# A transformer block with routed experts on one core: the stores of the shared expert's rows move from ScalarE's instruction stream to SyncE's

## The chip, the core and the metric

The kernel runs on one core of one Trainium2 chip. The core has five engines, each with its own instruction stream: TensorE (PE; matmuls into the eight PSUM banks), VectorE (DVE), ScalarE (ACT), GpSimd (POOL) and SyncE (SP, which only waits and starts transfers). They meet through semaphores. Transfers are done by 16 DMA engines. SyncE's transfers stand in the profile as queue q1, ScalarE's as q10, GpSimd's indirect ones as q0. The metric is device microseconds of one execution; lower is better.

## What is computed

Two batches of 1024 tokens of width 256 pass one block: a modulated layer norm and linear attention with 8 heads, a residual, a second modulated layer norm, and a feed-forward part with 32 experts, of which each token takes 6 that a router chooses, and a shared expert that every token takes. The part of the reference that matters here:

```
g = jnp.einsum('th,ehm->etm', xf, gate_w)
u = jnp.einsum('th,ehm->etm', xf, up_w)
eo = jnp.einsum('etm,emh->eth', jax.nn.silu(g) * u, down_w)
routed = jnp.einsum('te,eth->th', combine, eo)
shared = jax.nn.silu(xf @ sh_gate_w) * (xf @ sh_up_w) @ sh_down_w
return (routed + shared).reshape(b, s, h)
```

## The kernel before

Tokens are worked on in tiles of 128: 16 tiles, 8 per batch, and a batch is taken in two halves of 4 tiles. Each engine's stream is written out by hand, one function per engine inside `build_block`; what an engine does next is fixed by the order of its code and by semaphores. PSUM banks are handed out by a plan made ahead (`plan`, `plan_hidden`, `plan_rows`). For each bank one semaphore counts how often it was filled and one how often it was drained; `await_result` waits for the first, `await_read` for the second.

The stages are: attention and norm of both batches; the router's choice and, per batch, GpSimd's scatter of each token's row to its 6 experts' segments in the DRAM tensor `pair_rows` (L558, 96 indirect transfers, 6 per tile); the shared expert for both batches; the routed experts, a loop over blocks of 128 rows of `pair_rows`, whose results GpSimd adds into `token_sums` (L585); and the final sum.

The shared expert, half by half (tile numbers t from 0 to 15 over both batches): TensorE computes gate and up for three chunks of 128, 128 and 96 hidden features (`hidden`, L1331, 8 matmul instructions a chunk, 24 a half). ScalarE applies SiLU to a chunk (L703) and VectorE multiplies by up (L1021). Then TensorE multiplies each of the 4 tiles by the down weights (`shared_rows`, L1342, 6 instructions a tile). ScalarE copies a tile's 128x256 result from its bank to one of two buffers, `sh_rows[:, t % 2]` (L712), which drains the bank, and the buffer is stored to `token_sums[0]` (L714). The copy of tile t first waits until the store of tile t - 2 has landed. The banks are planned so that in the first batch the first half's four tiles stand in banks 4, 5, 6, 7, and the second half's third chunk of gate and up takes banks 6 and 7 again. The second half's tiles take turns in banks 4 and 5.

Between the first and the second batch TensorE turns the map of routed blocks (L1383, L1385), which VectorE casts to integers (L1073). SyncE's stream around here is: load the down weights; wait for the dispatch lists (`recs_ready`) and for VectorE's map columns (`mapf_ready`, L439); load the last 8 experts' gate and up weights, four transfers of 704 KB ("late weight loads", L417); wait for the map and for all scattered rows (L442, L443); read the map from SBUF into registers (L365) and load the first four blocks of routed rows (L446). Before its first routed matmul TensorE waits for all banks to be drained and for those rows. GpSimd waits for all 16 stores of the shared rows before its first add into `token_sums`.

Of the kernel before, what the change touches and what calls it, by code (L numbers as in the profile page):

```python
# [9 lines left out]
def build_block(nc, x_in, w_qkv, w_proj, b_proj, w_router, corr_bias, gate_w, up_w, down_w,  # L10
# [9 lines left out]
    B, N, C = x_in.shape  # L20
    T = B * N
    NT = T // P
    TB = NT // B
# [6 lines left out]
    HH = NH // KC  # L30
    VE = HD + 1
    E, _, M = gate_w.shape
    M2 = 2 * M
    KD = M // 2
# [20 lines left out]
    with ctx:  # L55
        def sb(name, shape, dt=f32):
            return ctx.enter_context(nc.sbuf_tensor(name, shape, dt))

        def sem(name):
            return ctx.enter_context(nc.semaphore(name))  # L60
# [18 lines left out]
        sums_v = [a.rearrange("(b p i) c -> p b i c", b=B, p=P) for a in token_sums]  # L79
# [18 lines left out]
        sh_rows = sb("sh_rows", [P, 2, C])  # L98
# [101 lines left out]
        sh_stored = [sem(f"shared_rows_stored{s}") for s in range(2)]  # L200
# [129 lines left out]
        def await_result(eng, key):  # L330
            bank, n = use[key]
            eng.wait_ge(filled[bank], n)
            return banks[bank]
# [4 lines left out]
        def free(key):  # L338
            return drained[use[key][0]]
# [5 lines left out]
        def await_read(eng, key):  # L345

            eng.wait_ge(free(key), use[key][1])

        def wait(eng, s, value):

            if not isinstance(value, int) or value > 0:
                eng.wait_ge(s, value)
# [9 lines left out]
        def load_values(eng, which, section, turn, first):  # L362


            _, values = nc.values_load_multi_w_load_instructions(  # L365
                map_i[0:1, bass.ds(section * MAP_W + 1 + first + R * turn, 2 * R)], engines=(which,),
                min_val=0, max_val=(E - 1, E * SEG - P)[section],
                skip_runtime_bounds_check_because="the map's entries are clamped where they are made")
            return values
# [22 lines left out]
        def _(sp):  # L392
# [21 lines left out]
            def load_gate_up(e0, e1, s):  # L414
                for a, w in enumerate((gate_w, up_w)):
                    for k in range(KC):
                        sp.dma_start(gu_v[:, e0:e1, k, a * M:(a + 1) * M],  # L417
                                     w[e0:e1, k * P:(k + 1) * P, :].rearrange("e p m -> p e m")).then_inc(s, 16)
# [5 lines left out]
            for b in range(B):  # L424
                for g in range(NG):
                    for i in range(GT - 2, GT):
                        await_read(sp, ("proj", b, g * GT + i))
                    t = b * TB + g * GT
# [10 lines left out]
            sp.wait_ge(mapf_ready, 1)  # L439
            load_gate_up(EARLY, E, ld_late)  # L440

            await_read(sp, ("map",))  # L442
            sp.wait_ge(dispatched, 16 * NT * TOPK)  # L443

# [40 lines left out]
            for g in range(NT // OT):  # L485
                t = g * OT
# [121 lines left out]
        def _(act_e):  # L608
# [4 lines left out]
            for g in range(2 * KC):  # L613
                key = ("wT", g)
# [90 lines left out]
            def shared_rows(b, g):  # L705

                for i in range(g * GT, (g + 1) * GT):
                    t = b * TB + i
                    key = ("sd", b, i)
                    ps = await_result(act_e, key)  # L710
                    wait(act_e, sh_stored[t % 2], 16 * (t // 2))
                    nc.scalar.activation(sh_rows[:, t % 2, :], ps[:, 0:C], ACT.Copy).then_inc(free(key), 1)  # L712
                    await_read(act_e, key)
                    act_e.dma_start(sums_v[0][:, b, i, :], sh_rows[:, t % 2, :]).then_inc(sh_stored[t % 2], 16)  # L714

            head(0, 0)
            tiles(0, 0)
# [18 lines left out]
            for b in range(B):  # L736
                for g in range(NG):
                    hidden(b, g)
                    shared_rows(b, g)
# [737 lines left out]
```

## Time and profile before

| | |
|---|---|
| median of 3 runs | 627.73 us (625.88 to 630.47) |
| the profiled execution | 633.14 us, of which the span is 631.4 us |
| PE busy | 483.1 us (77%) |
| POOL busy | 287.8 us (46%) |
| DVE busy | 215.5 us (34%) |
| ACT busy | 180.4 us (29%) |
| DMA queues, share of 16 engines | q1 33.7%, q0 24.2%, q10 1.0% |
| chain that ended last | PE 41%, DMA 19%, issue 14%, DVE 8% |

Times in the rows below are microseconds from the span's start. In a timeline a row gives start, duration, engine, line, operation, result<-operands and, in brackets, how long the engine had been idle and what ended that. "remote" or "another core or an unknown queue" means that the profile finds no instruction whose end explains the release; "issue" is time in which the engine waited for nothing that the profile shows. ACTq and SPq are transfers being issued. Matmuls' ends are modelled.

### The profile page before, as it was taken

What the parts mean: (1) busy time and instruction counts of PE and PEld (TensorE: products, weight loads), DVE (VectorE), ACT (ScalarE), POOL (GpSimd) and SP (SyncE); (2) the same over time, 40 slices, a digit from 0 to 9 for tenths busy, and PEclk for the clock granted to TensorE, in tenths of its full rate; (3) what the DMA queues carried; (4) which work ended last, traced back from release to release, by engine and by line L of the source; (5) the groups of instructions that cost most, each with busy time, mean ns of one, the idle gap of its engine ahead of it and who ended that gap; (6) DMA issues with size and microseconds to landing.
All of it is one profiled execution on the core that took longest, in us unless ns stands there. A gap on an engine that the chain in (4) does not pass through costs nothing.

```text
span 631.4 us, 9407 instructions
## 1 busy us (share of the span) xinstructions
PE 483.1 (77%) x1970; PEld 323.9 (51%) x1971; DVE 215.5 (34%) x738; ACT 180.4 (29%) x529; POOL 287.8 (46%) x257
## 2 busy tenths in 40 slices
PE   4998788865922942299789899999999999999800
PEld 3456554454500621155466566676676766666500
DVE  2636545537315400021122232323233333323227
ACT  2222222111200100022133444444444444435400
POOL 2206100447770777600045555555555555555432
PEclk9798969888675876599789999999999999999865
DMA  8999700124785663321285776566666667767456
GB/s 288 369 327 274 141 33 2 57 85 143 208 264 131 221 233 122 113 63 37 58 202 88 101 103 90 97 94 106 97 107 91 114 88 106 103 89 111 56 154 250
DMA packets 94254, 85.50 MB, mean 135 GB/s; under 512 B 22584, under 2 KB 88602, under 8 KB 94234
## 3 DMA queue, kind: packets, MB, share of 16 engines
q1 hardware_dynamic: 72346, 56.22, 33.7%
q0 software_dynamic: 19584, 26.96, 24.2%
q10 hardware_dynamic: 2304, 2.10, 1.0%
q8 instruction: 8, 0.13, 0.1%
q14 instruction: 12, 0.10, 0.1%
HBM read 45.12 MB, written 41.16 MB: 137 GB/s over the span
## 4 chain that ended last, share of the span: by engine, by line
PE 41%; DMA 19%; issue 14%; DVE 8%; ACTq 5%; another core or an unknown queue 4%; ACT 4%; SPq 2%; POOL 2%; POOLq 0%; DVEq 0%
DMA token_sums<-tok_buf,dest 11%; PE bank L1410 8%; PE bank L1425 6%; PE bank L1232 5%; DMA tok_buf<-pair_rows 5%; PE bank L1342 4%; ACTq L365 4%; PE bank L1331 4%; PE bank L1218 2%; PE bank L1418 2%; PE bank L1134 2%; PE bank L1403 2%; PE bank L1305 1%; ACT tok_buf L765 1%
## 5 line engine op out<-in xcount | busy, mean ns | idle before, releaser
L585 POOL DMA_INDIRECT token_sums<-tok_buf,dest x104 | 162.0, 1558 | 177.8 <-ACT tok_buf L765 81.8
L1410 PE MATMUL bank<-gate_up,tok_buf 128*128 x416 | 145.1, 472 | 8.5 <-DVE tok_buf L1084 5.8
L558 POOL DMA_INDIRECT pair_rows<-XH,rows_i x96 | 94.6, 986 | 77.0 <-DVE rows_i L1007 48.8
L1425 PE MATMUL bank<-down,tok_buf 88*128 x416 | 110.8, 389 | 0.0
L1410 PEld LDWEIGHTS bank<-gate_up,tok_buf 128*128 128x128 f32 x416 | 78.7, 194 | 44.4 <-issue 18.0
L1425 PEld LDWEIGHTS bank<-down,tok_buf 88*128 88x128 f32 x416 | 71.6, 192 | 7.9 <-issue 0.3
L1084 DVE COPY tok_buf<-bank 128x256 f32<-128x256 f32 x104 | 44.2, 425 | 64.0 <-PE bank L1403 62.0
L1342 PE MATMUL bank<-sh_dn,sT 128*128 128x256 f32 (+1 forms) x96 | 29.8, 470 | 40.4 <-issue 23.9
L765 ACT ACTIVATE tok_buf<-bank,tok_buf 128x256 f32<-128x256 f32 x104 | 49.2, 473 | 30.5 <-PE bank L1425 23.5
L747 ACT ACTIVATE tok_buf<-bank 128x176 f32<-128x176 f32 x104 | 33.1, 318 | 85.4 <-issue 43.2
L1094 DVE TENSOR_TENSOR dest<-tok_buf,zeros 128x1 int32<-128x1 int32 x104 | 16.6, 160 | 103.8 <-DMA tok_buf<-pair_rows 101.6
L1090 DVE TENSOR_TENSOR tok_buf<-tok_buf,bank 128x176 f32<-128x176 f32 x104 | 34.4, 331 | 46.9 <-ACT tok_buf L747 45.8
L1342 PEld LDWEIGHTS bank<-sh_dn,sT 128*128 128x128 f32 (+1 forms) x96 | 22.0, 236 | 49.2 <-issue 35.5
L1403 PEld LDWEIGHTS bank<-ident,tok_buf 128*128 128x128 f32 x208 | 27.7, 143 | 37.9 <-issue 28.7
L1403 PE MATMUL bank<-ident,tok_buf 128*128 128x128 f32 x208 | 41.6, 282 | 6.3 <-issue 5.5
L1418 PE MATMUL bank<-ident,tok_buf 128*88 128x128 f32 x208 | 40.8, 278 | 6.2 <-DVE tok_buf L1090 6.0
L1331 PE MATMUL bank<-tok_buf,sh_gu 128*128 128x512 f32 (+1 forms) x96 | 44.7, 624 | 0.0
L753 ACT ACTIVATE tok_buf<-bank 88x256 f32<-88x256 f32 x104 | 39.2, 377 | 5.8 <-PE bank L1418 0.5
L759 ACT ACTIVATE tok_buf<-tok_buf 128x1 f32 x104 | 21.0, 202 | 48.6 <-DMA tok_buf<-pair_rows 46.3
L1232 PE MATMUL bank<-down 128*128 128x512 f32 x64 | 34.2, 673 | 0.0
L712 ACT ACTIVATE sh_rows<-bank 128x256 f32<-128x256 f32 x16 | 6.2, 385 | 88.9 <-PE bank L1342 45.6
L1331 PEld LDWEIGHTS bank<-tok_buf,sh_gu 128*128 128x128 f32 (+1 forms) x96 | 18.3, 193 | 23.6 <-issue 23.5
(152 smaller groups left out, 438.4 us busy)
## 6 DMA issues: line engine op xcount, KB each, us to landing
tok_buf<-pair_rows SPq DMA_DIRECT2D x104, 128.0 KB
gate_up<-in_L_ffn_gate_w SPq DMA_DIRECT2D x8, 704.0 KB, 8.6
gate_up<-in_L_ffn_up_w SPq DMA_DIRECT2D x8, 704.0 KB, 8.5
down<-in_L_ffn_down_w SPq DMA_DIRECT2D x2, 2816.0 KB
pair_rows<-zeros SPq DMA_DIRECT2D x1, 4672.0 KB, 28.1
gate_up<-token_sums SPq DMA_DIRECT2D x16, 256.0 KB, 6.0
XH<-in_L_attn_x SPq DMA_DIRECT2D x4, 512.0 KB, 9.9
token_sums<-zeros SPq DMA_DIRECT2D x1, 2048.0 KB, 10.5
```

The lines of the kernel that those rows point to most:

```text
L558: nc.gpsimd.indirect_dma_start(out=pair_rows, out_offset=bass.IndirectOffsetOnAxis(ap=rows_i[:, t, k:k + 1], axis=0), in_=XH[:, t, :], in_ ...
L585: nc.gpsimd.indirect_dma_start(out=token_sums[c % 2], out_offset=bass.IndirectOffsetOnAxis(ap=dest[:, c:c + 1], axis=0), in_=yw[:, c, :], ...
L753: nc.scalar.activation(aT[0:KD, c % 2, :, :], banks[3][0:KD, 0:2 * P].rearrange("p (m n) -> p m n", m=2), ACT.Copy).then_inc(aT_copied, 1)
L765: nc.scalar.activation(yw[:, c, :], banks[4 + c % 2][:, 0:C], ACT.Copy, scale=pair_weight[:, c:c + 1]).then_inc(y_scaled, 1)
L1084: V.tensor_copy(xT[:, c % 2], banks[0][:, 0:C].rearrange("p (k n) -> p k n", k=KC)).then_inc(xT_copied, 1)
L1232: last = mm(ps[:, :], hT[:, k, a:a + P], wT[:, k, C:3 * C], start=k == 0, stop=k == KC - 1)
L1331: last = mm(ps[0:n, :], sh_gu[:, s, k, a:a + n], h2T[:, b, k, g * W:(g + 1) * W], start=k == 0, stop=k == KC - 1)
L1342: last = mm(ps[:, 0:C], sT[0:n, m, i * P:(i + 1) * P], sh_dn[0:n, m, :], start=m == 0, stop=m == len(SC) - 1)
L1403: last = nc.tensor.transpose(banks[0][:, k * P:(k + 1) * P], xg[:, s, k * P:(k + 1) * P], ident[:, :])
L1410: last = mm(banks[1 + c % 2][:, 0:M2], xT[:, c % 2, k, :], gate_up[:, bass.ds(e * (KC * M2) + k * M2, M2)], start=k == 0, stop=k == KC - 1)
L1418: last = nc.tensor.transpose(banks[3][0:KD, m * P:(m + 1) * P], act[:, c % 2, m * KD:(m + 1) * KD], ident[:, :])
L1425: last = mm(banks[4 + c % 2][:, 0:C], aT[0:KD, c % 2, m, :], down[0:KD, bass.ds(e * C + m * E * C, C)], start=m == 0, stop=m == 1)
```

## The change

The two lines with which ScalarE waits for its own copy and starts the store go. SyncE gets a loop over the 16 tiles that waits until a tile's bank is drained, which the copy does, and starts the same store with the same semaphore. The loop stands behind the late weight loads and ahead of the wait for the map.

```diff
@@ SyncE
             sp.wait_ge(mapf_ready, 1)
             load_gate_up(EARLY, E, ld_late)
 
+
+            for b in range(B):
+                for i in range(TB):
+                    t = b * TB + i
+                    await_read(sp, ("sd", b, i))
+                    sp.dma_start(sums_v[0][:, b, i, :], sh_rows[:, t % 2, :]).then_inc(sh_stored[t % 2], 16)
+
             await_read(sp, ("map",))
             sp.wait_ge(dispatched, 16 * NT * TOPK)
@@ ScalarE
                     ps = await_result(act_e, key)
                     wait(act_e, sh_stored[t % 2], 16 * (t // 2))
                     nc.scalar.activation(sh_rows[:, t % 2, :], ps[:, 0:C], ACT.Copy).then_inc(free(key), 1)
-                    await_read(act_e, key)
-                    act_e.dma_start(sums_v[0][:, b, i, :], sh_rows[:, t % 2, :]).then_inc(sh_stored[t % 2], 16)
```

SyncE's stream between the late weight loads and the first routed rows, as the difference of the two programs (`sh_rows` to `token_sums` are the stores; the first four of sixteen, the last two, and what follows):

```order
 L417 DMA gate_up<-in_L_ffn_up_w 128x8x176 x2
+L447 DMA token_sums<-sh_rows 128x256 [waits bank4_drained]
+L447 DMA token_sums<-sh_rows 128x256 [waits bank5_drained]
+L447 DMA token_sums<-sh_rows 128x256 [waits bank6_drained]
+L447 DMA token_sums<-sh_rows 128x256 [waits bank7_drained]
...
+L447 DMA token_sums<-sh_rows 128x256 [waits bank4_drained]
+L447 DMA token_sums<-sh_rows 128x256 [waits bank5_drained]
 L365 TENSOR_LOAD down [waits rows_dispatched,bank6_drained]
```

The 16 stores come between the last weight load and the read of the map, so the read of the map now stands behind the store of the last tile.

ScalarE's stream from the first half's second copy to the second half's last SiLU, before:

```order
L712 ACTIVATE sh_rows<-bank 128x256 [waits bank5_filled]
L714 DMA token_sums<-sh_rows 128x256 [waits bank5_drained]
L712 ACTIVATE sh_rows<-bank 128x256 [waits shared_rows_stored0,bank6_filled]
L714 DMA token_sums<-sh_rows 128x256 [waits bank6_drained]
L712 ACTIVATE sh_rows<-bank 128x256 [waits shared_rows_stored1,bank7_filled]
L714 DMA token_sums<-sh_rows 128x256 [waits bank7_drained]
L703 ACTIVATE sT<-bank 128x512 [waits bank7_filled,bank0_filled]
```

and with the change:

```order
L719 ACTIVATE sh_rows<-bank 128x256 [waits bank5_filled]
L719 ACTIVATE sh_rows<-bank 128x256 [waits shared_rows_stored0,bank6_filled]
L719 ACTIVATE sh_rows<-bank 128x256 [waits shared_rows_stored1,bank7_filled]
L710 ACTIVATE sT<-bank 128x512 [waits bank7_filled,bank0_filled]
L710 ACTIVATE sT<-bank 128x512 [waits bank2_filled]
```

The copies stay where they were and keep their waits for the stores; the stores' issues between them are gone.

## Rows read from the trace of the kernel before

**Rows 1.** Span of the core in us and mean granted TensorE clock.
```profile
core 0: 631.4 us, clock 0.870
```
**Rows 2.** Busy us by stretch: stretch, length, PE, PEld, DVE, ACT, POOL, PEclk, DMA, GB/s.
```profile
234.40:265.00 30.60, 6.70 (x14) 4.37 (x15) 0.00 (x0) 0.77 (x2) 23.22 (x25) 0.56 0.34 122
...
269.40:301.30 31.90, 31.45 (x97) 17.37 (x96) 5.90 (x12) 7.43 (x16) 0.00 (x0) 1.00 0.18 54
```
**Rows 3.** Timeline of PE, 195 to 318 us, in the shared expert.
```profile
213.63 10.46 PE L1331 MATMUL bank<-tok_buf,sh_gu 128*128 128x512 f32 x24
...
234.45 3.77 PE L1342 MATMUL bank<-sh_dn,sT 96*128 96x256 f32 x8 [9.15 <-DVE sT L1021]
...
265.00 2.93 PE L1342 MATMUL bank<-sh_dn,sT 128*128 128x256 f32 x6 [13.87 <-issue]
```
**Rows 4.** Timeline of ACT: first issue, copies of tiles 2, 4, 5, 6 and 10.
```profile
209.37 0.35 ACTq L714 DMA_DIRECT2D token_sums<-sh_rows  x1
...
212.53 0.39 ACT L712 ACTIVATE sh_rows<-bank 128x256 f32<-128x256 f32 x1 [0.91 <-PE bank L1342]
...
247.76 0.38 ACT L712 ACTIVATE sh_rows<-bank 128x256 f32<-128x256 f32 x1 [19.79 <-remote]
...
264.56 0.39 ACT L712 ACTIVATE sh_rows<-bank 128x256 f32<-128x256 f32 x1 [16.42 <-remote]
...
271.57 0.39 ACT L712 ACTIVATE sh_rows<-bank 128x256 f32<-128x256 f32 x1 [6.62 <-remote]
...
283.92 0.39 ACT L712 ACTIVATE sh_rows<-bank 128x256 f32<-128x256 f32 x1 [0.91 <-PE bank L1342]
```
**Rows 5.** Chain that ended last, in order of time: start, us, what.
```profile
238.22 9.98 issue
...
301.28 2.98 issue
...
346.43 3.96 DMA tok_buf<-pair_rows
...
551.68 2.15 DMA tok_buf<-pair_rows
```
**Rows 6.** Timeline of DVE: after the first scatters, the third product, the map.
```profile
134.67 0.17 DVE L887 TENSOR_SCALAR down<-bank 128x8 f32<-128x8 f32 x1 [6.10 <-remote]
...
233.71 0.68 DVE L1021 TENSOR_TENSOR sT<-sT,bank 96x512 f32<-96x512 f32 x1 [9.17 <-remote]
...
273.35 0.42 DVE L1073 CAST down<-bank 1x256 int32<-1x256 f32 x1
```
**Rows 7.** Timeline of POOL: the last scatter of token rows.
```profile
263.98 0.96 POOL L558 DMA_INDIRECT pair_rows<-XH,rows_i  x1 [0.30 <-issue]
```
**Rows 8.** Timeline of SP: zero fill, last two late weight loads, routed rows' loads.
```profile
47.18 1.82 SPq L422 DMA_DIRECT2D pair_rows<-zeros  x1
...
213.94 4.93 SPq L417 DMA_DIRECT2D gate_up<-in_L_ffn_up_w  x2
...
275.87 29.56 SPq L446 DMA_DIRECT2D tok_buf<-pair_rows  x5
```
**Rows 9.** DMA queues from 212 to 220 us: packets, MB, share of 16 engines.
```profile
q1 hardware_dynamic: 1757, 1.23, 53.5%
...
q10 hardware_dynamic: 432, 0.39, 14.3%
```
**Rows 10.** DMA queues from 220 to 230 us (no row of q10 there).
```profile
q1 hardware_dynamic: 2403, 1.66, 51.3%
```
**Rows 11.** DMA queues from 228.5 to 232 us: the only queue there.
```profile
q0 software_dynamic: 147, 0.46, 38.1%
```
**Rows 12.** Page, DMA issues: count, KB each, median us from issue to landing.
```profile
pair_rows<-zeros SPq DMA_DIRECT2D x1, 4672.0 KB, 28.1
...
x_rows<-XH SPq DMA_DIRECT2D x4, 512.0 KB, 5.2
```
**Rows 13.** DMA issues from 69 to 77 us, the same columns.
```profile
x_rows<-XH SPq DMA_DIRECT2D x1, 512.0 KB, 7.4
```

## Prediction

> **What bounds the kernel now.** I read the span first, 631.4 us [rows 1]; the profiled execution took 633.14 us, 5.4 more than the median of the runs shown (627.73), so the sum below is made against 633.14 and carried to the median as a difference. Then I read the busy time by stage, around the only place that the diff touches. From 269.4 to 301.3 us TensorE is busy 31.45 of 31.90 us [rows 2]: the shared expert of the second batch is bound by matmuls alone. Just before, from 234.4 to 265.0, it is busy 6.70 of 30.60 us, at a granted clock of 0.56 [rows 2]. That hole is what the reader should look at, because the first batch's second half (call its token tiles 4 to 7) is copied and stored in it.
>
> The hole is not an engine at work. TensorE ends the matmuls of tiles 4 and 5 at 234.45 + 3.77 = 238.22 [rows 3]; ScalarE copies tile 4 at 247.76 and tile 5 only at 264.56, each time released by something that the view calls "remote" [rows 4]. In the chain of work the same wait appears as 9.98 us in which nothing is seen to be waited for [rows 5]. Tile 6 is copied at 271.57, again on "remote" [rows 4]. VectorE's third product of that half starts at 233.71, released after 9.17 us by "remote" [rows 6], while TensorE's matmuls for it ended at 213.63 + 10.46 = 224.1 [rows 3]. So here TensorE's results are announced up to 26 us late. GpSimd sends indirect scatters through the whole stretch, one every 0.96 + 0.30 us; the last starts at 263.98 [rows 7], and after 271.6 each copy follows its matmuls closely. The same late release stands at 134.67, 6.10 us [rows 6], during the first batch's scatters, where ScalarE stores nothing. So ScalarE's stores are not needed for it.
>
> **The change, part by part.** *Removed from ScalarE:* 16 store issues of 0.35 us, 5.6 us together [rows 4]. In the matmul-bound stretch ScalarE waits 0.91 us for TensorE before each copy [rows 4], and in the hole it waits far longer, so this is worth 0. That cover would be gone only if copy and issue together (0.39 + 0.35 us) exceeded the spacing of 0.91 + 0.39 = 1.30 us.
>
> *Added to SyncE, first half.* The stores stand behind the four late weight loads, whose issue ends at 213.94 + 4.93 = 218.9 [rows 8]. Before, the first stores left at 209.37 and the third copy, which needs the first store's landing, ran at 212.53 [rows 4]. Now the first store cannot leave before 218.9, and it follows the loads in SyncE's own queue. That queue (q1) still moves 2403 packets between 220 and 230 us [rows 10] and shows none from 228.5 on [rows 11]. ScalarE's queue (q10) put 432 packets through between 212 and 220, three stores of 144, beside 1757 of the loads [rows 9]: a queue of its own passes the loads. That a store on SyncE's queue does not pass is suggested by the 4672 KB zero fill, issued from 47.18 and landing 28.1 us later, at 75.3: the 512 KB store issued behind it, after 69, takes 7.4 us and so lands after 76.4, while the four such stores have a median of 5.2 [rows 8, 12, 13]. I therefore put the first store's landing, and the third copy, at 229.0 instead of 212.53 (bounds: 219 plus a landing of 2.15 [rows 5], so 221, if it passes; 231 if the queue empties late), and the fourth copy at 229.5.
>
> The Trainium skill, page "DMA: Bandwidth & Descriptors", section "Queues, rings and completion order", says that SyncE and ScalarE each own one row of rings and that a DMA engine takes the descriptors of a ring in order; by that too the store comes after the loads, and the rows of the zero fill agree.
>
> Who waits for these two copies? The last gate and up products of the second half go into the banks that they free. TensorE can run 16 of its 24 matmuls and must hold the last 8 until 229; at 10.46/24 us each they end at 229 + 3.5 = 232.5 instead of 224.1. From there I let the late releases run as before. Third product 9.6 us later: 242.1. Tile 4's copy 247.76 - 233.71 = 14.05 us after that: 256.2. Tile 5's copy would be another 16.8 us later, 273, but the late releases ended at 271.6, so I take 271.6 instead of 264.56. Tile 7's matmuls, which start 0.44 us after that copy (265.00 [rows 3]), start at 272.0: **7.0 us** later, and all the matmul-bound rest shifts with them. Bounds: 0, if what ends the late releases frees tile 5 by 264.56 in spite of the later start; 14, if the third product itself comes only at 271.6: tiles 4 and 5 (3.77) and tile 6 (2.93) then still lie ahead, and tile 7 starts at about 279.
>
> *Added to SyncE, steady part.* From 269.4 on a store leaves SyncE when the copy has ended, as it left ScalarE. Tile 10's copy at 283.92 was released by TensorE, not by a store [rows 4]; I take 0, at most 1 us.
>
> *SyncE, end of the stage.* SyncE used to wait for the map and load the first 128 routed rows long before they were needed: map cast done at 273.35 + 0.42, first row load issued at 275.87, 2.10 us later [rows 6, 8]. Now all 16 stores stand ahead of this. TensorE needed 2.98 us after the last copy's end before its first routed transpose [rows 5]. SyncE will need 0.35 for the last store, 2.10 to read the map, and a landing of 2.15 to 3.96 us [rows 5], together 4.6 to 6.4. So the routed loop starts 1.6 to 3.4 us later; with little else moving I stay near the low end, **1.8 us**. Behind this wait the record loads move too; ScalarE needs them several us later, which hides them.
>
> Sum: 7.0 + 1.8 = 8.8 us. 633.14 + 8.8 = 641.9 for an execution like the profiled one, and 627.73 + 8.8 = 636.5 for the median.
>
> **Rivals.**
> *Absorbed.* The hole ends with the scatters whatever happened in it, and only the end of the stage costs: 627.7 + 1.8 = 629.5. For it: the last scatter starts at 263.98 [rows 7] and nothing in the change moves it. Against: each late release waits for the one before it, and the third is started 8 us later.
> *The store passes the loads.* If SyncE's stores interleave with the loads, the first half is as before and again 629.5 results. The zero fill speaks against it.
> The Trainium skill, same page, section "Issuing engines are not separate DMA queues", says that issuing from another engine only saves the issuer's time; by that the result is this 629.5, and no row here shows it for two transfers of one queue.
> *More late.* The third product is held to the end of the hole: 14 + 1.8, so 643; part of the way, 640.
> *Faster.* The late releases are a pile-up of the busy 212 to 230 us, when TensorE produced results beside loads, stores and scatters. With TensorE held until 229 they might not build up. Then 229 + 3.5, four tiles at 1.3, the 4.4 us from 265.0 to 269.4 and the 31.9 of the second batch [rows 2] give 274, against 301.3: 27 us less, plus 1.8, so 602. It decides if tile 4's release comes within about 8 us of its matmuls. Against: tile 5's was 26 us late at a time when only the scatters were running.
>
> **How the numbers follow.** Forecast 0.54; absorbed 0.20; passes 0.05; more late 0.14; faster 0.07. A measurement of this kernel can tell about 1% from no change; 1% is 6.3 us, the line at 634.0. Some of the forecast's own spread (633 to 639) lies below it, so I move 0.03: slower 0.65, within 1% 0.28, faster 0.07. The range from 628 to 643 holds the first four cases with their bounds and leaves out the faster one and tails.
>
> **What would show it.** Right: the third copy starts about 16 us later, released by a DMA or by "remote"; SyncE's stores start at about 219; TensorE has a new gap before its last 8 hidden matmuls of the second half; the busy stretch of the second batch begins about 7 us later and has the same length; the first routed transpose comes 4.6 us or more after the last copy instead of 2.98. Wrong: a third copy before 222 (the store passed); tile 7's matmuls at 265 as before (absorbed); tile 5's copy within a few us of its matmuls (faster).

## The result and the profile after

The changed kernel takes 632.61 us (median of 11 runs, 629.53 to 638.86), the kernel before 630.47 (11 runs, 625.88 to 632.95). The ratio is 1.0055, with a 95% interval of 1.0031 to 1.008: slower by 2 to 5 us, which is half a per cent. The range given held the time, and the sign was the forecast one; the forecast of 8.8 us was more than twice too much. The range held it at its low end, which it had from the rivals: the forecast's own spread was 633 to 639. The time also lies below 634.0, the prediction's line between "slower" and "within 1%", so the outcome is the one that it gave 0.28, not 0.65. The median of before is now 2.7 us above the 627.73 of the three runs shown ahead; from 630.47 the sum would give 639.3, and the rival "absorbed", 1.8 us above before, 632.3. That rival is close to what came out.

The profiled execution of the changed kernel takes 633.95 us, with a span of 632.2 us against 631.4. ScalarE's timeline shows the third copy held as forecast, and the copies of tiles 4 to 7 far earlier than forecast; before, they stand in [rows 4]. The columns are those of the timelines above.

```profile
226.94 0.39 ACT L719 ACTIVATE sh_rows<-bank 128x256 f32<-128x256 f32 x1 [16.88 <-DMA token_sums<-sh_rows]
...
239.08 0.38 ACT L719 ACTIVATE sh_rows<-bank 128x256 f32<-128x256 f32 x1 [7.34 <-issue]
253.78 0.38 ACT L719 ACTIVATE sh_rows<-bank 128x256 f32<-128x256 f32 x1 [14.32 <-remote]
268.48 0.38 ACT L719 ACTIVATE sh_rows<-bank 128x256 f32<-128x256 f32 x1 [14.32 <-remote]
270.62 0.39 ACT L719 ACTIVATE sh_rows<-bank 128x256 f32<-128x256 f32 x1 [1.76 <-remote]
```

The third copy waits 16.88 us for a store, against none before. Tile 5 is copied at 253.78, where before it was 264.56. VectorE's third product of the half, with the end of the wait for TensorE beside it:

```profile
233.50 0.68 DVE L1026 TENSOR_TENSOR sT<-sT,bank 96x512 f32<-96x512 f32 x1 [2.86 <-PE bank L1336]
```

It follows its matmuls at once, where before it came 9.6 us after them [rows 6]. TensorE's timeline from the hold on:

```profile
227.38 6.08 PE L1336 MATMUL bank<-tok_buf,sh_gu 128*96 128x512 f32 x8 [8.27 <-issue]
...
254.21 2.93 PE L1347 MATMUL bank<-sh_dn,sT 128*128 128x256 f32 x6 [11.77 <-issue]
...
259.03 6.87 PE L1336 MATMUL bank<-tok_buf,sh_gu 128*128 128x512 f32 x15
266.36 0.59 PE L1336 MATMUL bank<-tok_buf,sh_gu 128*128 128x512 f32 x1 [0.46 <-issue]
271.55 6.18 PE L1336 MATMUL bank<-tok_buf,sh_gu 128*96 128x512 f32 x8 [4.60 <-ACT sT L710]
```

It stands still for 8.27 us before the last 8 hidden matmuls, as said. Tile 7's matmuls begin at 254.21 instead of 265.00 [rows 3], and the first 16 of the 24 matmuls of the second batch's first hidden block are done by 266.95, where before the block began at 269.35. Then TensorE waits again, for ScalarE, until 271.55. The last scatter starts at 263.27, 0.7 us earlier than before [rows 7]:

```profile
263.27 0.96 POOL L565 DMA_INDIRECT pair_rows<-XH,rows_i  x1 [0.30 <-issue]
```

The end of the stage, in the chain that ended last (start, us, what):

```profile
298.81 0.39 ACT sh_rows L719
299.20 0.02 issue
299.22 0.32 SPq L447
...
299.65 2.02 SPq L365
...
301.87 2.17 DMA tok_buf<-pair_rows
304.04 0.04 issue
304.09 0.70 PE bank L1408 x2
```

The first routed transpose comes at 304.09, 4.89 us after the last copy's end (299.20). Before it was 2.98 [rows 5].

The difference of the two spans, 0.8 us, is made of four parts. The scatters start and end 0.7 us earlier. From the start of the last scatter to the last copy's end it is 299.20 - 263.27 = 35.93 us instead of 300.89 + 0.38 - 263.98 = 37.29: 1.4 us less. From there to the first routed transpose it is 1.9 us more. And the rest, routed loop and final sum, is 632.2 - 304.09 = 328.1 instead of 327.1 us, 1.0 more; this part differs by more than that between executions (323.4 to 334.6 in the kernels below), and no cause of it is claimed. Nor are the 1.4 us shown to come from the hold: in the kernel with the second batch's stores alone on SyncE, below, the first batch's code is that of before, and the same stretch is 301.15 - 265.08 = 36.07 us.

### The profile page after: what moved, and what is told of

It is laid out like the page before. It is cut to its first block, busy times and chain, and to the rows that moved or that the text cites. A ratio compares the mean times of both kernels' runs of the same rounds, so it can differ in the third digit from the quotient of the medians.

```text
span 632.2 us, 9407 instructions
## 1 busy us (share of the span) xinstructions
PE 488.3 (77%) x1970; PEld 327.0 (52%) x1971; DVE 214.7 (34%) x738; ACT 178.3 (28%) x529; POOL 287.4 (45%) x257
## 4 chain that ended last, share of the span: by engine, by line
PE 37%; DMA 20%; issue 16%; another core or an unknown queue 8%; DVE 7%; ACTq 5%; ACT 4%; SPq 2%; POOL 1%; POOLq 0%; DVEq 0%
DMA token_sums<-tok_buf,dest 11%; PE bank L1415 8%; DMA tok_buf<-pair_rows 5%; PE bank L1430 5%; PE bank L1237 5%; ACTq L365 4%; PE bank L1336 3%; PE bank L1347 2%; PE bank L1223 2%; PE bank L1408 2%; PE bank L1423 2%; PE bank L1139 2%; PE bank L1310 1%; DMA x_rows<-XH 1%
## 5 line engine op out<-in xcount | busy, mean ns | idle before, releaser
L1415 PE MATMUL bank<-gate_up,tok_buf 128*128 x416 | 147.2, 477 | 8.8 <-DVE tok_buf L1089 6.0
L1336 PE MATMUL bank<-tok_buf,sh_gu 128*128 128x512 f32 (+1 forms) x96 | 49.5, 672 | 13.3 <-issue 8.7
L1347 PE MATMUL bank<-sh_dn,sT 128*128 128x256 f32 (+1 forms) x96 | 26.8, 436 | 22.4 <-issue 15.1
L1347 PEld LDWEIGHTS bank<-sh_dn,sT 128*128 128x128 f32 (+1 forms) x96 | 20.4, 219 | 29.8 <-issue 25.9
```

The lines of the kernel that those rows point to most:

```text
L1336: last = mm(ps[0:n, :], sh_gu[:, s, k, a:a + n], h2T[:, b, k, g * W:(g + 1) * W], start=k == 0, stop=k == KC - 1)
L1347: last = mm(ps[:, 0:C], sT[0:n, m, i * P:(i + 1) * P], sh_dn[0:n, m, :], start=m == 0, stop=m == len(SC) - 1)
L1415: last = mm(banks[1 + c % 2][:, 0:M2], xT[:, c % 2, k, :], gate_up[:, bass.ds(e * (KC * M2) + k * M2, M2)], start=k == 0, stop=k == KC - 1)
```

## Experiments

The theory after the result (A): the change is two terms. The read of the map behind the last store costs 1.9 us. The hold costs nothing, since what comes after the hole is set by the end of GpSimd's scatters. The rival (B): the end is hidden, and the loss is made in the first batch. For the hole itself: the late releases come with the scatters (S), or from a pile-up of weight loads and scatters (L).

**Second batch's stores alone on SyncE.** The changed kernel, with the loop on SyncE for the second batch only and the first batch's stores back on ScalarE:

```diff
-            for b in range(B):
+            for b in range(1, B):
@@ ScalarE, after the copy
+                    if b == 0:
+                        await_read(act_e, key)
+                        act_e.dma_start(sums_v[0][:, b, i, :], sh_rows[:, t % 2, :]).then_inc(sh_stored[t % 2], 16)
```

> Stores of tiles 0 to 7 stay on ScalarE, those of tiles 8 to 15 go to SyncE, ahead of its read of the map. This is the end-of-stage term alone. Theory A (two terms of opposite sign): the stretch from 210 to 270 us is that of before, and the first routed transpose comes about 4.9 us after the last copy's end, as in the changed kernel, instead of 2.98; the time is 1.9 us above before (ratio about 1.003). Theory B (the end is hidden, and what the changed kernel loses it loses in the first batch, where the third copy was held): the transpose comes about 3 us after the last copy and the ratio is 1.000.

Ratio 1.0048 (1.001 to 1.0086). Its chain at the end of the stage:

```profile
300.76 0.39 ACT sh_rows L719
...
301.60 2.02 SPq L365
...
303.82 2.19 DMA tok_buf<-pair_rows
306.00 0.04 issue
306.05 0.47 PE bank L1411
```

4.90 us from the last copy's end to the first transpose: the map's read, 2.02, and the landing, 2.19, are in the open. Theory A holds for the end of the stage; B, with no difference, is excluded by the interval.

One thing expected did not come: the stretch from 210 to 270 us is not that of before, though the first batch's code is. The third product, and the copies of tiles 4 to 7:

```profile
227.78 0.68 DVE L1029 TENSOR_TENSOR sT<-sT,bank 96x512 f32<-96x512 f32 x1 [5.95 <-remote]
```

```profile
233.39 0.38 ACT L719 ACTIVATE sh_rows<-bank 128x256 f32<-128x256 f32 x1 [9.92 <-remote]
245.27 0.38 ACT L719 ACTIVATE sh_rows<-bank 128x256 f32<-128x256 f32 x1 [11.50 <-remote]
261.37 0.38 ACT L719 ACTIVATE sh_rows<-bank 128x256 f32<-128x256 f32 x1 [15.72 <-issue]
271.21 0.38 ACT L719 ACTIVATE sh_rows<-bank 128x256 f32<-128x256 f32 x1 [9.45 <-remote]
```

Before, the third product started at 233.71, and the copies stood at 247.76, 264.56, 271.57 and 272.41 (tiles 4 to 6 in [rows 4]). So two executions, with the same code in this stretch, differ by up to 19 us there (tile 5), and a difference between two single profiles is not by itself the work of an edit.

**First batch's stores alone on SyncE.** As above with `range(1)` on SyncE and `b == 1` on ScalarE.

> Stores of tiles 0 to 7 go to SyncE behind the late weight loads, those of tiles 8 to 15 stay on ScalarE. This is the hold of the third copy alone. Theory A: the third copy runs at about 227 us, TensorE's late releases are spread as in the changed kernel, TensorE gets to the second batch's hidden matmuls before 262, and the last copy comes 1 to 2 us earlier than in before, so the ratio is 0.997 to 0.998. Theory B: the hold costs what the changed kernel costs, 2 to 3 us (ratio 1.004 to 1.005). The forecast's term would be 7 us (1.011).

Ratio 0.9984 (0.9957 to 1.0011). The third copy runs at 230.63, tile 5's at 259.52, and the first transpose comes 2.95 us after the last copy. The forecast's 7 us (1.011) and B's 1.004 are excluded; a gain is not shown. Two details were missed: TensorE gets to the second batch's hidden matmuls at 264.48, not before 262, and the last copy comes 3.5 us earlier than in before, not 1 to 2.

**The hold without SyncE's stores.** The kernel before, with one wait more:

```diff
                     wait(act_e, sh_stored[t % 2], 16 * (t // 2))
+                    if t == 2:
+                        act_e.wait_ge(ld_late, 16 * (2 + 2 * KC))
```

> The kernel before, all stores on ScalarE, but the third copy also waits until the late weight loads have landed (about 227 us). It holds TensorE's last 8 hidden matmuls as the changed kernel does, with no store on SyncE. Theory A, if the hold itself and not the queue makes the difference: first batch as in the changed kernel, end of the stage as in before, ratio 0.997 to 0.998, the same as with the first batch's stores on SyncE. If the queue matters instead, the ratio is 1.000 or above and differs from that kernel's by more than 0.003.

Ratio 1.0 (0.9965 to 1.0034). The third copy comes at 228.96, and the copies of tiles 4 to 7 at 240.31, 255.71, 271.11 and 273.25, the pattern of the changed kernel. Holding ScalarE for 16 us is worth nothing that can be measured, here and with the first batch's stores on SyncE; the 0.997 to 0.998 of theory A is not told from 1. It does not differ by more than 0.003 from the kernel with the first batch's stores on SyncE, so the queue is not shown to matter.

**Rows loaded ahead of the last stores.** All stores on SyncE; between the two batches' stores it reads the map and loads the first four blocks:

```diff
+            store_shared(0)
             await_read(sp, ("map",))
             sp.wait_ge(dispatched, 16 * NT * TOPK)
@@
             for c in range(R):
                 load_rows(c, cols[c])
+            store_shared(1)
```

> All 16 stores on SyncE, but the read of the map and the first four loads of routed rows stand between the first batch's stores and the second batch's. Theory A: the rows are loaded at about 275 us as in before, the first routed transpose follows the last copy by about 3 us, and the hold's small gain stays: ratio 0.997 to 0.998. Theory B: 1.004 to 1.005, as the changed kernel, since the end was hidden there.

Ratio 0.9962 (0.993 to 0.9993). SyncE's timeline shows the order, and TensorE's the end:

```profile
278.59 1.91 SPq L455 DMA_DIRECT2D tok_buf<-pair_rows  x4
281.14 19.89 SPq L447 DMA_DIRECT2D token_sums<-sh_rows  x8
```

```profile
303.64 0.66 PE L1411 MATMUL bank<-ident,tok_buf 128*128 128x128 f32 x2 [3.38 <-issue]
```

The last copy ends at 300.69, so the first transpose is back at 2.95 us after it. As A expects.

**The changed kernel and that version again**, on one chip and against the same runs of before.

> The changed kernel once more, on the same chip and against the same runs of before as the kernel that loads the routed rows ahead of the last stores. If the change is the sum of its two terms, a hold worth 0 to -1.4 us and an end of the stage worth +1.9 us, the ratio is 1.001 to 1.003; the first measurement, 1.0055, would then lie at the high end. If there is a third term, it is 1.004 to 1.007 again. In the trace the first routed transpose follows the last copy by 4.9 us.

> All 16 stores on SyncE, with the read of the map and the first loads of routed rows between the two batches' stores, once more. If only the end of the stage separates it from the changed kernel, it is 1.9 us (0.3%) below it, and at 0.997 to 1.000 of before. The first measurement, 0.9962, was 0.9% below the changed kernel; if that stands there is a third term.

The change: 1.0014 (0.998 to 1.0048), with 4.85 us at the end of the stage. The version: 0.9985 (0.995 to 1.0021), with 2.95. They are 0.29% apart, 1.8 us, the size of the end of the stage. In the first measurements they were 0.93% apart; this repeat does not show a third term, and with intervals of 0.35% either way it does not exclude one. In the two profiles the way from the start of the last scatter to the first transpose differs by 3.2 us (302.56 - 262.42 against 301.12 - 264.22), 1.3 more than the end of the stage; where that lies stands in the last section. The version came out 0.15 and 0.4% below before, but only the first of its intervals lies below 1, and the kernel with the first batch's stores alone on SyncE (0.9984) is not told from it: a gain over before is not shown.

**Late weight loads last.** The kernel before, with `load_gate_up(EARLY, E, ld_late)` moved behind the first loads of routed rows, so that nothing but scatters and ScalarE's stores moves data between 220 and 260 us.

> The kernel before, but the four late weight loads are issued after the first loads of routed rows (about 276 us) instead of at 213, so that from 205 to 265 us only GpSimd's scatters and ScalarE's stores move data. Theory S (TensorE's late releases come with the scatters): tiles 4 to 7 are still copied 10 us and more after their matmuls, the releases come in order again about 7 us after the last scatter, and the ratio is between 0.995 and 1.005. Theory L (they are a pile-up of the weight loads with the scatters): copies follow their matmuls within 2 us, TensorE reaches the second batch before 245, and the time falls by 20 us or more (ratio 0.97 or less).

Ratio 0.9979 (0.994 to 1.0017). ScalarE's copies of tiles 5, 6 and 7:

```profile
237.96 0.38 ACT L712 ACTIVATE sh_rows<-bank 128x256 f32<-128x256 f32 x1 [7.36 <-remote]
...
251.29 0.38 ACT L712 ACTIVATE sh_rows<-bank 128x256 f32<-128x256 f32 x1 [12.94 <-remote]
...
268.09 0.38 ACT L712 ACTIVATE sh_rows<-bank 128x256 f32<-128x256 f32 x1 [16.42 <-remote]
```

The copies of tiles 5, 6 and 7 come 10.6, 17.9 and 26.8 us after TensorE had ended their matmuls; tile 4's, at 230.22, comes only 2.9 us after the matmuls of tiles 4 and 5 had ended, less than S expected. The late releases are there without the loads, and the time does not fall by 20 us: theory L falls. Early in the stretch they are shorter (the third product starts at 224.60). Whether the loads add to them is not shown: with the loads it started at 233.71 in one execution and at 227.78 in another of the same code.

**Scatters ten us later.** The kernel before, with GpSimd held until tile 3 is copied:

```diff
-            dispatch(22, NT * TOPK)
+            dispatch(22, TB * TOPK)
+            await_read(pool, ("sd", 0, 3))
+            dispatch(TB * TOPK, NT * TOPK)
```

> The kernel before, but GpSimd starts the second batch's 48 scatters only when ScalarE has copied tile 3, at about 214 us instead of 203.5. Theory S (the end of the scatters decides when the shared expert can go on): last scatter at about 274.5, releases in order about 7 us later, first routed transpose about 40 us after the start of the last scatter as before, so the time is 10 to 11 us longer (ratio about 1.017). Theory of the forecast (each late release is a step of TensorE's own order, and the scatters' end only caps it): TensorE's chain starts at the same times, the first tiles are released earlier, and the ratio is 1.00 to 1.005.

Ratio 1.0104 (1.0016 to 1.0191), about 6.6 us, on 4 runs; the interval holds both the 1.017 of theory S and the 1.005 of the other, so the traces have to decide. The last scatter, and TensorE's timeline:

```profile
274.58 0.96 POOL L558 DMA_INDIRECT pair_rows<-XH,rows_i  x1 [0.30 <-issue]
```

```profile
224.59 5.54 PE L1344 MATMUL bank<-sh_dn,sT 128*128 128x256 f32 x24
...
282.63 3.65 PE L1333 MATMUL bank<-tok_buf,sh_gu 128*96 128x512 f32 x4 [6.45 <-DVE sT L1023]
...
310.71 0.66 PE L1405 MATMUL bank<-ident,tok_buf 128*128 128x128 f32 x2 [3.38 <-issue]
```

TensorE is done with tiles 4 to 7 at 230, where the kernel before needed until 267.93, and still the routed loop starts 6.4 us later (310.71 against 304.26). The scatters end 10.6 us later, and TensorE has the second batch's work done only after them. This is theory S in sign and place: although TensorE's own chain was done with the first batch 38 us earlier, the routed loop started later. In the trace its 10 to 11 us were too many, because more work lay behind TensorE when the scatters ended (36.1 us from the start of the last scatter to the first transpose, not 40.3).

**Fewer matmuls in the hole.** The changed kernel, with two of the three chunks in the down product of tiles 4 to 7.

> The changed kernel, but tiles 4 to 7 leave out the third chunk of their down product (4 matmuls and 4 weight loads instead of 6 and 6), so the output is another one. In the changed kernel the copies of tiles 4, 5 and 6 are 14.70 us apart each. Theory R (while the scatters run TensorE's results are announced at a rate per instruction, 14.70/12 = 1.2 us each): the copies of tiles 4, 5 and 6 stand 9 to 11.5 us apart. Theory T (a release comes at a pace in time, whatever TensorE ran): 14 to 15 us apart as in the changed kernel. In either case the first routed transpose stays about 40.8 us after the start of the last scatter if the scatters' end decides, or comes up to 8 us earlier if TensorE's chain does.

```profile
240.79 0.38 ACT L719 ACTIVATE sh_rows<-bank 128x256 f32<-128x256 f32 x1 [4.68 <-remote]
251.28 0.38 ACT L719 ACTIVATE sh_rows<-bank 128x256 f32<-128x256 f32 x1 [10.10 <-remote]
262.48 0.38 ACT L719 ACTIVATE sh_rows<-bank 128x256 f32<-128x256 f32 x1 [10.82 <-remote]
```

The copies stand 10.49 and 11.20 us apart, not 14.70: theory T falls, and R's range holds both. The comparison is of single executions, but in the six other profiles of kernels that hold ScalarE the copies of tiles 4 and 5 are 14.70 to 16.80 us apart. Yet the first transpose comes 41.1 us after the start of the last scatter (265.40), as in the changed kernel (40.8): a shorter chain on TensorE brought nothing. Its single time, 634.02 us, says no more.

## Why the prediction was right and wrong, step by step

*Removed issues worth 0:* right. In the second batch ScalarE waits 0.91 to 0.92 us for TensorE before each copy but the first of a half, where it waits longer, as before.

*The store comes after the loads:* right. The third copy ran at 226.94, forecast 229.0, and SyncE's first store was issued at 217.69, forecast 219. The queues from 222 to 226 and from 226 to 228.5 us show q1 running out there:

```profile
q1 hardware_dynamic: 1473, 1.08, 83.2%
```

```profile
q1 hardware_dynamic: 22, 0.02, 2.8%
```

That is also the ring order which the Trainium skill states ("DMA: Bandwidth & Descriptors", "Queues, rings and completion order"); the rival by the section on issuing engines, that the first half stays as it was, did not come out, though its time nearly did.

*"From there I let the late releases run as before":* this step failed, and with it the term of 7.0 us. I carried 9.6, 14.05 and 16.8 us over as lengths that belong to the products and tiles. They do not: in the execution above with the first batch's code of before, tile 4's copy came 5.61 us after the third product, not 14.05, and tile 5's 11.88 us after that, not 16.8. In the changed kernel the third product came at 233.50 instead of 242.1, tile 4's copy at 239.08 instead of 256.2, tile 7's matmuls at 254.21 instead of 272.0. The sign that the second batch's busy stretch begins 7 us later did not come either.

What fits the traces is that the delay grows with the number of TensorE instructions whose results are not yet announced, and that TensorE adds none while it is held. For it: in all seven profiles of kernels that hold ScalarE the third product follows its matmuls within 0.04 us, and with fewer instructions a tile the copies stand closer. It remains an argument. It is half the mechanism of the rival "faster": by that rival's test, tile 4 within about 8 us of its matmuls, it came true (2.8 us after 236.24), but tile 5 was still 17.5 us late.

It did not make the kernel faster, because the other rival, "absorbed", holds further down: ScalarE, too, needs TensorE's announcements, and in every one of the 11 traces the last wait of ScalarE in this stretch that the view puts down to "remote" ends 7.35 to 8.00 us after the start of the last scatter, also where the scatters were moved by 10.6 us. The term of 7.0 us measured nothing that can be told from zero in the timed runs (0.9984 and 1.0 for the hold alone). So the time fell into the range because another case than the forecast one came true, and not because its sum was right.

*End of the stage, 1.8 us:* right; 1.9 measured, and shown by itself in the kernel with only the second batch's stores moved.

*Steady part 0:* right; the copies stand 1.30 us apart as before.

*The sum* is then 1.9 us and a hold that is not told from zero. The two measurements of the change, 1.0055 and 1.0014, are 3.5 and 0.9 us. The interval of the first, from 1.0031, begins where the sum ends (1.9 of 630 us is 0.3%); what made it that high is not known.

## What to carry to other kernels

Before a wait's length is carried into a sum, ask whether it belongs to the instruction, to a backlog, or to an end set elsewhere: here delaying a whole engine by 16 us cost nothing that could be measured, since the scatters' end set the pace. Before two profiles are compared inside such a stretch, look at how far two executions of the same code differ there: up to 19 us here. What does cost is the order within one engine's stream: a read that had slack was put behind the last of 16 stores and came out in the open, 2.0 us for the read and 2.2 for the load. When stores move to the engine that also prefetches, put the prefetch ahead of the last of them.

## What was not expected of the hardware

While GpSimd's indirect scatters run back to back, TensorE's results reach the other engines late, and the delay depends on how many instructions TensorE ran. With 6 matmuls and 6 weight loads a tile, the copies of tiles 4 and 5 stand 14.70 to 16.80 us apart in the six profiles that hold ScalarE; with 4 and 4, 10.49. That is 1.2 to 1.4 us an instruction, but it is no fixed rate: with the late weight loads last, the copies of tiles 4 to 7 stand 7.74, 13.33 and 16.80 us apart with the same instructions. All the distances named here are within 0.04 us of multiples of 0.70 us; why is not known. It happens with no weight loads beside the scatters, and it is over 7.35 to 8.00 us after the start of the last one. By which path these results travel, and whether it would be so in an execution that no profile records, no run here shows.

The clock takes part of what an early start gives. In the changed kernel TensorE idled 4.60 us before 271.55 and its next 8 matmuls took 6.18 us. In the kernel with the first batch's stores alone on SyncE it idled 0.88 us, and the same 8 took 3.94, TensorE restarting at nearly the same distance from the last scatter (8.28 and 8.49 us after its start):

```profile
272.40 3.94 PE L1339 MATMUL bank<-tok_buf,sh_gu 128*96 128x512 f32 x8 [0.88 <-ACT sT L710]
```

Busy time by stretch, from 271.5 to 280.0 us, with the granted clock third from the end, in the changed kernel and then in that one:

```profile
271.50:280.00 8.50, 8.45 (x19) 4.07 (x20) 3.12 (x7) 1.47 (x3) 0.00 (x0) 0.70 0.05 15
```

```profile
271.50:280.00 8.50, 7.59 (x26) 4.47 (x26) 3.75 (x9) 2.69 (x6) 0.00 (x0) 1.00 0.37 99
```

The granted clock of 1.00 is the upper of the two levels, 2.4 GHz; the 0.70 is a mean over both, 0.50 (1.2 GHz) from 271.55 to 276.0 and 1.00 from 277.7 on. The other profiles of the kernels with a hold fall into the same two groups. Where TensorE idled 0.36 or 0.50 us before these 8 matmuls (the two profiles of the version that loads the rows early), they took 3.94 us; where it idled 3.89 us (the changed kernel again), 5.86 us (the hold without SyncE's stores) or 11.16 us (fewer matmuls in the hole), they took 5.26, 6.30 and 6.42. The last copy ends 33.8 to 34.0 us after the start of the last scatter in the first group and 35.3 to 36.8 in the second. The changed kernel again and the version again have the same code on TensorE and ScalarE, and the same on SyncE up to the first batch's last store, and yet one is in each group. So which group a profile falls into varies from one execution to the next, and the group is worth 1.3 to 2.9 us, most of it in these 8 matmuls: as much as the change itself. How often the timed runs fall into either is not known.
